# A diagonal LSTM over images: packed narrow diagonals, merged products, GpSimd left out of the steps, one chain a step ahead

## What was changed

No wait and no instruction of GpSimd is left in the steps: VectorE makes the low half of x and adds x to h. Once a block's last diagonal has at most 128 columns the add is one operation for the block. f\*c and i\*g become one product of twice the columns (f and i lie beside each other in `fio`, the cell and g in `cell_g`). For diagonals of up to 128 columns the sums of f, i and o share one PSUM bank with a slot each, a bias matmul goes into each gate, and ScalarE reads the three with one sigmoid; the banks alternate by step. One power of two scales all weights, where each gate had its own. Only chain 0 carries the left-hand column, and writes it and the coming row for both chains. The order of steps is chain 0 one step, then chain 0 and chain 1 in turn with chain 0 one step ahead (`LEAD = 1`). The normalisation stands behind the add, in one or two shares a block. The statistics of images 8 to 15 all come behind chain 0's first step. Left out of the diff: most of the removed lines, declarations, the DMA queue, the weight and bias set-up.

```diff
+def first_column(t):
+    return max(0, t - (W - 1)) * B
+
+def pixels(t):
+
+    return (min(t, H - 1) + 1) * B - first_column(t)
+
+def left(c, t):
+
+    return int(c == 0 and t < H - 1)
+
+def small(t):
+
+    return pixels(t) + left(0, t) <= SLOT
+
+def place(t):
+    for k, (t0, n, _, _) in enumerate(BLOCKS):
+        if t < t0 + n:
+            return k, t - t0
+
+def plan_units():
+
+    units = [(0, t) for t in range(LEAD)]
+    for t in range(STEPS - LEAD):
+        units += [(0, t + LEAD), (1, t)]
+    return units + [(1, t) for t in range(STEPS - LEAD, STEPS)]
+
+UNITS = plan_units()
+POS = {unit: u for u, unit in enumerate(UNITS)}
+LARGE = [0]
+for _c, _t in UNITS:
+    LARGE.append(LARGE[-1] + (not small(_t)))
+
+def shares(k):
+
+    return 1 if k == 0 or BLOCKS[k][3] <= NARROW else 2
+
+def shares_to(k):
+    return sum(shares(j) for j in range(k + 1))
+
+def share_at(k, i):
+
+    if k + 1 == NBLK or i >= shares(k + 1):
+        return None
+    each = B // shares(k + 1)
+    return i, i * each, each
+
+def adds_to(k):
+
+    return sum(1 if small(t0 + n - 1) else n for t0, n, _, _ in BLOCKS[:k + 1])
...
+        h_hi = sb("h_hi", [P, CH + 1, (H + 2) * B], F16)
+        h_lo = sb("h_lo", [P, CH + 1, (H + 2) * B], F16)
+        h_out = sb("h_out", [P, CH, B * (H + 1)], F32)
+        cell_g = sb("cell_g", [P, CH + 1, 2, B * (H + 1)], F32)
+        fio = sb("fio", [P, CH, 3, B * H], F32)
...
+            def split_low(c, k, part, first, count):
+                images = slice(first, first + count)
+                dve.wait_ge(s_xhi[c], shares_to(k - 1) + part + 1)
+                nc.vector.tensor_tensor(block_ap(x_lo[:, c, k % HBUF], k)[:, :, :, images],
+                                        block_ap(x_norm[:, c], k)[:, :, :, images],
+                                        block_ap(x_hi[:, c, k % HBUF], k)[:, :, :, images],
+                                        ALU.subtract).then_inc(s_xlo[c], 1)
+
+            def spread(column):
+                return column.unsqueeze(1).to_broadcast([P, CH, B])
+
+            def coming_row(flat, size, t):
+
+                start = B * (t + 1) + 1
+                return flat[:, start:start + 2 * (size - 1)].rearrange("p (c n) -> p c n", c=CH)[:, :, 0:B]
+
+            def coming_state(buf, t):
+                return coming_row(buf[:].rearrange("p c n -> p (c n)"), (H + 2) * B, t + 1)
+
+            def cell_update(u, c, t):
+                n, a = pixels(t) + left(c, t), first_column(t)
+                if 0 < t < H:
+                    dve.wait_ge(s_new, t)
+                if small(t):
+                    dve.wait_ge(s_read, u + 1)
+                else:
+                    dve.wait_ge(s_fig, LARGE[u + 1])
+                both = fio[:, c, 0:2, 0:n]
+                nc.vector.tensor_tensor(both, both, cell_g[:, c, :, a:a + n], ALU.mult).then_inc(s_prod, 1)
+                dve.wait_ge(s_prod, u + 1)
+                nc.vector.tensor_tensor(cell_g[:, c, 0, a:a + n], fio[:, c, 0, 0:n], fio[:, c, 1, 0:n],
+                                        ALU.add).then_inc(s_c, 1)
+                if left(c, t):
+                    nc.vector.tensor_tensor(coming_row(cell_g[:].rearrange("p c s n -> p (c s n)"), 2 * B * (H + 1), t),
+                                            spread(fio[:, c, 0, n - 1:n]), spread(fio[:, c, 1, n - 1:n]),
+                                            ALU.add).then_inc(s_new, 1)
+
+            def hidden(u, c, t):
+                n, a = pixels(t) + left(c, t), first_column(t)
+                tanh, o = cell_g[:, c, 1, a:a + n], fio[:, c, 2, 0:n]
+                h = h_columns(c, t, n)
+                hi, low = (buf[:, c, B + a:B + a + n] for buf in (h_hi, h_lo))
+                dve.wait_ge(s_tc, u + 1)
+                last = nc.vector.tensor_tensor(hi, o, tanh, ALU.mult)
+                if left(c, t):
+                    last = nc.vector.tensor_tensor(coming_state(h_hi, t), spread(o[:, n - 1:n]),
+                                                   spread(tanh[:, n - 1:n]), ALU.mult)
+                last.then_inc(s_hhi, 1)
+                nc.vector.tensor_tensor(h, o, tanh, ALU.mult).then_inc(s_h, 1)
+                dve.wait_ge(s_h, u + 1)
+                last = nc.vector.tensor_tensor(low, h, hi, ALU.subtract)
+                if left(c, t):
+                    last = nc.vector.tensor_tensor(coming_state(h_lo, t), spread(h[:, n - 1:n]),
+                                                   spread(hi[:, n - 1:n]), ALU.subtract)
+                last.then_inc(s_hlo, 1)
+
+            def add_x(c, t):
+                k, i = place(t)
+                t0, n, _, _ = BLOCKS[k]
+                here = x_raw[:, c, k % XBUF]
+                if not small(t0 + n - 1):
+                    m = pixels(t)
+                    out, h = step_columns(here, t, m), h_columns(c, t, m)
+                elif i + 1 == n:
+                    size = OFFSET[k + 1] - OFFSET[k]
+                    out, h = here[:, 0:size], h_out[:, c, 0:size]
+                else:
+                    return
+                nc.vector.tensor_tensor(out, out, h, ALU.add).then_inc(s_out[c], 1)
...
             def start(c):
...
                 group_stats(c)
-                block_arrived(c, 0)
                 normalise(c, 0, 0, B)
-                if c == 0:
-                    image_stats(B, NB - LATE, done=6)
-
-            run(start, step)
+                split_low(c, 0, 0, 0, B)
+
+            for n, by in enumerate((2.0 ** 14, 2.0 ** 3, 2.0 ** -8, 0.0)):
+                nc.vector.memset(ones[32 * n:32 * n + 32, :], by)
+            image_stats(0)
+            weight_scales()
+            split_bias()
+            for m in range(1, B):
+                image_stats(m)
+            start(0)
+            for u, (c, t) in enumerate(UNITS):
+                if (c, t) == (1, 0):
+                    start(1)
+                cell_update(u, c, t)
+                hidden(u, c, t)
+                add_x(c, t)
+                if u > 0:
+                    before, (k, i) = UNITS[u - 1][0], place(UNITS[u - 1][1])
+                    if share_at(k, i):
+                        split_low(before, k + 1, *share_at(k, i))
+                k, i = place(t)
+                if share_at(k, i):
+                    normalise(c, k + 1, *share_at(k, i)[1:])
+                if u < LEAD:
+                    for m in range(B + u * B // LEAD, B + (u + 1) * B // LEAD):
+                        image_stats(m)
...
+            def gates_small(u, c, t):
+                n, a = pixels(t) + left(c, t), first_column(t)
+                bank_g, bank_fio = banks[c][2 * (t % 2)], banks[c][2 * (t % 2) + 1]
+                act.wait_ge(s_pre[GT], u + 1)
+                nc.scalar.activation(cell_g[:, c, 1, a:a + n], bank_g[:, 0:n], ACT.Tanh, scale=down[:, 0:1])
+                act.wait_ge(s_pre[O], u + 1)
+                nc.scalar.activation(fio[:, c, :, 0:n],
+                                     bank_fio[:, 0:3 * SLOT].rearrange("p (g n) -> p g n", g=3)[:, :, 0:n],
+                                     ACT.Sigmoid, scale=down[:, 0:1]).then_inc(s_read, 1)
+
+            def gates_large(u, c, t):
+                n, a = pixels(t) + left(c, t), first_column(t)
+                for g, out, func in ((F, fio[:, c, 0, 0:n], ACT.Sigmoid), (I, fio[:, c, 1, 0:n], ACT.Sigmoid),
+                                     (GT, cell_g[:, c, 1, a:a + n], ACT.Tanh), (O, fio[:, c, 2, 0:n], ACT.Sigmoid)):
+                    act.wait_ge(s_pre[g], LARGE[u + 1] if g in (F, I) else u + 1)
+                    last = nc.scalar.activation(out, banks[c][g][:, 0:n], func, bias=bias[:, g:g + 1],
+                                                scale=down[:, 0:1])
+                    if g == GT:
+                        last.then_inc(s_fig, 1)
+                last.then_inc(s_read, 1)
+
+            def tanh_cell(u, c, t):
+                n, a = pixels(t) + left(c, t), first_column(t)
+                act.wait_ge(s_c, u + 1)
+                nc.scalar.activation(cell_g[:, c, 1, a:a + n], cell_g[:, c, 0, a:a + n], ACT.Tanh).then_inc(s_tc, 1)
...
+            for u, (c, t) in enumerate(UNITS):
+                if (c, t) == (1, 0):
+                    split_high(1, 0, 0, 0, B)
+                if small(t):
+                    gates_small(u, c, t)
+                else:
+                    gates_large(u, c, t)
+                if u > 0:
+                    before, (k, i) = UNITS[u - 1][0], place(UNITS[u - 1][1])
+                    if share_at(k, i):
+                        split_high(before, k + 1, *share_at(k, i))
+                tanh_cell(u, c, t)
...
+            def gate_sums(c, t):
+
+                if not small(t):
+                    return [banks[c][g][:, :] for g in range(G)]
+                bank_g, bank_fio = banks[c][2 * (t % 2)], banks[c][2 * (t % 2) + 1]
+                return [bank_fio[:, 0:SLOT], bank_fio[:, SLOT:2 * SLOT], bank_g[:, 0:SLOT],
+                        bank_fio[:, 2 * SLOT:3 * SLOT]]
+
```

(169 more changed lines are left out.)

214 lines of the change are left out of this document (68 added, 146 removed).

## What the kernel has to compute

```python
def _L0_conv_ref(x, w_is, b_is, w_ss, b_ss):
    xs = skew(x)                      # row i shifted right by i: [B,C,H,W+H-1]
    i_s = jnp.einsum('oi,bihw->bohw', w_is, xs) + b_is[None, :, None, None]

    def step(carry, ist):             # one diagonal, 127 of them in order
        h, c = carry
        h_shift = jnp.pad(h, ((0, 0), (0, 0), (1, 0)))[:, :, :-1]
        s_s = jnp.einsum('oi,bih->boh', w_ss[:, :, 0], h_shift) + jnp.einsum('oi,bih->boh', w_ss[:, :, 1], h) + b_ss[None, :, None]
        gates = ist + s_s
        ofi = jax.nn.sigmoid(gates[:, :3 * C])
        o, f, ig = (ofi[:, :C], ofi[:, C:2 * C], ofi[:, 2 * C:])
        g = jnp.tanh(gates[:, 3 * C:])
        c_new = f * c + ig * g
        h_new = o * jnp.tanh(c_new)
        return ((h_new, c_new), h_new)
    _, hs = lax.scan(step, (h0, c0), jnp.moveaxis(i_s, 3, 0))
    return unskew(jnp.moveaxis(hs, 0, 3), W)

# x: (16, 128, 64, 64) float32; _gn: group norm, 32 groups of 4 channels
x = x + _L0_conv_ref(_gn(x), w_is, b_is, w_ss, b_ss)
```

## Where the time went without the edit

| | before |
|---|---|
| median of 3 runs | 1215.13 us (1214.02 to 1215.55) |
| span of the profiled execution | 1213.7 us |
| TensorE (PE) busy | 1065.6 us, 88% |
| TensorE weight loads (PEld) busy | 723.2 us, 60% |
| VectorE (DVE) busy | 1118.0 us, 92% |
| ScalarE (ACT) busy | 708.9 us, 58% |
| GpSimd (POOL) busy | 489.4 us, 40% |
| chain that ended last, by engine | DVE 54%, PE 34%, issue 7%, ACT 2%, DMA 2% |

### Profiler output for the unedited kernel

How to read it: one execution, slowest core, us unless ns; L and a number is a source line. 1 busy time by engine, 2 the same in 40 slices (tenths; PEclk the granted TensorE clock), 3 DMA queues, 4 the chain that set the end, 5 groups by cost and what they waited for, 6 DMA issues and landing times.

```text
span 1213.7 us, 23678 instructions
## 1 busy us (share of the span) xinstructions
PE 1065.6 (88%) x9176; PEld 723.2 (60%) x9176; DVE 1118.0 (92%) x2538; ACT 708.9 (58%) x1469; POOL 489.4 (40%) x515
## 2 busy tenths in 40 slices
PE   0005778999999999999999999999999999999886
PEld 0005667887766655555444444555566678888776
DVE  8997999999999999999999888897989999999997
ACT  2005766666565555556565555565665666666788
POOL 2003344444445435444444344343534444444332
PEclk9999999999999999999999999999999999999997
DMA  9990211222211321303021211203022022111110
GB/s 363 406 391 24 72 49 58 66 75 83 93 61 41 109 77 42 126 1 130 26 106 41 90 64 63 92 26 109 2 100 92 10 75 75 66 59 49 52 43 29
DMA packets 28480, 107.20 MB, mean 88 GB/s; under 512 B 4048, under 2 KB 6736, under 8 KB 27344
## 3 DMA queue, kind: packets, MB, share of 16 engines
q1 hardware_dynamic: 28368, 105.69, 24.1%
HBM read 70.06 MB, written 35.62 MB: 87 GB/s over the span
## 4 chain that ended last, share of the span: by engine, by line
DVE 54%; PE 34%; issue 7%; ACT 2%; DMA 2%; POOL 0%; SPq 0%; DVEq 0%; POOLq 0%
PE gate L626 15%; DVE cell L415 8%; DVE act_g L412 7%; DVE x_norm L394 7%; DVE act_f L410 7%; DVE h_lo L446 5%; DVE h_hi L433 5%; DVE stats L315 4%; DVE h_out L438 4%; PE gate L629 4%; PE gate L630 4%; PE gate L612 4%; PE gate L614 4%; PE gate L613 4%; DVE h_lo L444 2%
## 5 line engine op out<-in xcount | busy, mean ns | idle before, releaser
L626 PE MATMUL gate<-h_hi,w_t 128*128 128x9 f16 (+63 forms) x4064 | 573.7, 275 | 34.4 <-DVE h_hi L435 16.8
L549 POOL TENSOR_TENSOR x_raw<-x_raw,h_out 128x9 f32<-128x9 f32 (+63 forms) x254 | 247.7, 975 | 526.9 <-DVE h_out L438 526.9
L626 PEld LDWEIGHTS gate<-h_hi,w_t 128*128 128x128 f16 x4064 | 329.8, 99 | 187.7 <-DVE h_hi L435 27.0
L530 POOL TENSOR_TENSOR x_lo<-x_norm,x_hi 128x144 f16<-128x144 f32 (+16 forms) x186 | 227.5, 1223 | 129.0 <-ACT x_hi L479 127.4
L493 ACT ACTIVATE act_i<-cell 128x9 f32<-128x9 f32 (+63 forms) x254 | 106.3, 418 | 294.3 <-DVE cell L415 293.4
L629 PE MATMUL gate<-h_lo,w_t 128*128 128x9 f16 (+63 forms) x1016 | 264.7, 276 | 15.3 <-DVE h_lo L446 14.0
L612 PE MATMUL gate<-x_hi,w_t 128*128 128x9 f16 (+63 forms) x1016 | 260.5, 275 | 9.3 <-POOL x_lo L540 9.3
L630 PE MATMUL gate<-h_lo,w_t 128*128 128x9 f16 (+63 forms) x1016 | 263.4, 275 | 0.0
L613 PE MATMUL gate<-x_hi,w_t 128*128 128x9 f16 (+63 forms) x1016 | 260.5, 275 | 0.0
L614 PE MATMUL gate<-x_lo,w_t 128*128 128x9 f16 (+63 forms) x1016 | 260.5, 275 | 0.0
L487 ACT ACTIVATE act_f<-gate,bias,down 128x9 f32<-128x9 f32 (+63 forms) x254 | 141.5, 557 | 107.6 <-PE gate L630 106.3
(11 more groups left out here) (50 smaller groups left out, 793.5 us busy)
## 6 DMA issues: line engine op xcount, KB each, us to landing
stage<-in_x SPq DMA_DIRECT2D x64, 512.0 KB, 11.0
x_raw<-in_x_diag SPq DMA_DIRECT2D x4, 1024.0 KB, 5.0
out_diag<-x_raw SPq DMA_DIRECT2D x4, 1024.0 KB, 4.0
x_raw<-in_x_diag SPq DMA_DIRECT2D x4, 960.0 KB, 4.8
out_diag<-x_raw SPq DMA_DIRECT2D x4, 960.0 KB, 4.6
x_raw<-in_x_diag SPq DMA_DIRECT2D x4, 896.0 KB, 4.6
out_diag<-x_raw SPq DMA_DIRECT2D x4, 896.0 KB, 6.2
x_raw<-in_x_diag SPq DMA_DIRECT2D x4, 832.0 KB, 4.3
```

Of the source, the lines that this page charges most:

```text
L549: nc.gpsimd.tensor_tensor(here, here, h, ALU.add).then_inc(s_out[c], 1)
L626: nc.tensor.matmul(out[g], w_t[:, l, g, part, :], high_of[part], start=False, stop=False)
```

## Timing with the edit

Change in run time: -1.2%.

The kernel after takes 1200.16 us (median of 4 runs, 1199.98 to 1200.35), the one before 1215.07 us: a ratio of 0.9878, 95% interval 0.9866 to 0.9890, or 14.9 us less. The span of the profiled execution fell from 1213.7 to 1198.1 us.

The account below looks back on a forecast made before the run. TensorE was taken to bound wide diagonals, VectorE and its waits narrower ones. From 1215 us, gains of 1, 13, 3 and 6 and costs of 11 and 2 gave 1205 us, 1186 to 1226 for eight in ten.

Parts of the forecast that it names:

- the reason named first: Narrower diagonals: VectorE and its waits set the pace; beside GpSimd's split the cell sum takes 0.87 us, an equal-sized product 0.26.
- Wide steps: Wide diagonals: TensorE sets the pace, 36 matmuls a step stay, one left-hand column of chain 1 goes; about 1 us gain.
- Middle steps: 23 steps of 230 to 330 us: nearly no gain, 4.3 us each by matmuls, TensorE 94% busy already; 3 us.
- Growing narrow steps: Some 40 growing steps of the two chains: 0.3 to 0.4 us less each, 13 us gain.
- The step of 2.7 us at 105 columns: One chain's step at 105 columns: about 2.7 us after the change, from 0.26 us an operation, against 3.07 before.
- the risk that was named as the strongest for a slower kernel: Some 50 middle-width steps: empty tanh wait and bunched normalise and split work cost 0.4 us each, 1226 us; slower 0.20.
- Last steps and end: 32 last steps gain 0.2 us each, 6 us; chain 1's last two steps in a row cost 2 us.
- Start: Start: statistics no longer fill the group statistics' waits, second half comes behind a whole first step; costs 11 us.

## Review

### Why the prediction came out right, and which of its steps failed

The kernel was forecast at 1205 us: gains of 1 us in the wide steps, 13 in the growing narrow ones, 3 in the middle ones and 6 in the last, costs of 11 us at the start and 2 at the end. It took 1200.16 us, inside the range of 1186 to 1226. The direction was right, and so was the reason named first, but the number came out near because misses of 5 to 11 us in both directions cancelled. What each stage gained is counted below where both kernels have done as many steps.

**The main cause.** VectorE no longer runs beside GpSimd. With the split of x and the sum with x put back on GpSimd, all else left as changed but for a second half of h_out that spares VectorE waits for GpSimd's sum, the kernel took 1214.43 us: 14.3 of the 14.9 us were gone, though VectorE had fewer instructions. With the sum alone put back it took 1216.48 us. Beside GpSimd an h_lo operation of 16 columns lasted 0.83 us instead of 0.17, and an h_hi operation of 312 columns 1.49 us instead of about 0.5. In the steps from 224 to 368 columns the mean cell sum fell from 985 ns in the kernel before to 476 ns. The Trainium skill states this in SBUF — State Buffer, section "SBUF: two separate sides": a VectorE operation with two SBUF inputs, or in a mode that uses both ports, and a GpSimd operation take one shared port pair as an exclusive lock, for a whole instruction. The trace agrees for the operations with two tensor inputs. Those with one were held up too: x_norm, 384 operations of the same shapes in both kernels, lasted 534 ns on the mean before and 434 ns after, and one of 256 columns beside GpSimd 2.32 us instead of 0.52. No run shows in which mode it works.
```profile
L394 DVE TENSOR_SCALAR x_norm<-x_raw,mean,rstd 128x80 f32<-128x80 f32 (+11 forms) x384 | 183.3, 534 | 0.0
```
```profile
L350 DVE TENSOR_SCALAR x_norm<-x_raw,mean,rstd 128x80 f32<-128x80 f32 (+11 forms) x384 | 140.2, 434 | 0.0
```

**Other parts, each taken back alone.** f\*c and i\*g as two products: 1209.84 us, 9.7 us more. Without packing the narrow diagonals: 1207.96 us, 7.8 more. Without the step ahead: 1202.48 us, 2.3 more. These and the 14.3 make more than 14.9. One reason is that the change also has costs, 4.9 us of them at the start; for the rest the parts must depend on each other, and how was not tried.

**Wide steps, forecast to gain 1 us: right.** They gained 0.3 us from 368 growing columns, over 512, to 296 falling ones. TensorE sets their pace: an operation more for VectorE left a step of 488 to 504 columns at 7.66 us.

**Middle steps, forecast to gain 3 us and nothing above: failed, and it is the largest miss.** The 3 us were for the 23 steps of 230 to 330 us, up to 288 columns, and there the size was fair: 4.4 us from 224 to 288 columns. The next 20 steps, from 288 to 368 columns, gained 9.2 us, and the sum had no term for them. The step that failed is reading TensorE's busy share (94% up to 330 us, 97% behind) as a limit nearly reached. A busy share takes in the time that a matmul needs to finish, as TensorE's timeline after shows, start and duration:
```profile
362.32 0.30 PE L600 MATMUL gate<-h_lo,w_t 128*128 128x320 f16 x1
362.46 0.30 PE L602 MATMUL gate<-h_lo,w_t 128*128 128x320 f16 x1
362.59 0.30 PE L600 MATMUL gate<-h_lo,w_t 128*128 128x320 f16 x1
```
One starts every 0.137 us and each counts 0.30, so gaps of up to 0.16 us show as busy. Start to start, 36 matmuls of 320 columns are 4.9 us, near the mean step of the kernel after (4.88 us from 288 to 328 columns); the kernel before took 5.29 us there, 8% more, at 97% busy. The Trainium skill warns of this in Perfetto Trace Analysis, section "Identifying the Most-Contended Engine": matmul busy time is no measure of how near TensorE is to its limit. The trace agrees, with these numbers.

**Growing narrow steps, forecast to gain 13 us: failed.** From the third diagonal up to 224 columns they gained 4.2 us. The step of 2.7 us at 105 columns was well estimated: from 72 to 136 columns the kernel after took 2.68 us a step on the mean. What failed was its partner: 3.07 us was a heavy step of the kernel before, with three x_norm operations and a held-up sum in it, and not the mean, which was 2.73 us over the same 16 steps. The taken-back parts show gains here too (4.7 us worse with GpSimd back, 2.4 without packing, 3.6 with two products, each corrected for its start), 10.7 us together, so some 6 us were lost to something or the parts overlap. The likeliest cause is the empty wait for the cell's tanh, the risk that was named as the strongest for a slower kernel: VectorE's idle time ahead of h_hi rose from 6.8 to 18.4 us in these steps, while its busy time fell from 144.1 to 129.3 us. That was not tried by itself. The step ahead is not the cause: without it these steps gained 4.4 us.

The groups of h_hi in this stretch, before (103.1 to 256.4 us) and after (110.6 to 262.5), with busy time, mean and idle time ahead:
```profile
L433 DVE TENSOR_TENSOR h_hi<-act_o,act_i 128x17 f16<-128x17 f32 (+27 forms) x55 | 15.4, 280 | 6.8 <-ACT act_i L493 6.5 <-issue 0.3
```
```profile
L398 DVE TENSOR_TENSOR h_hi<-fio,cell_g 128x8 f16<-128x8 f32 (+54 forms) x55 | 15.9, 288 | 18.4 <-ACT cell_g L487 18.4
```

**Last steps and end, forecast to gain 6 us and cost 2: right in size, taken together.** Behind the diagonal of 160 columns the kernel after gained 3.3 us, the end included. Packing was needed for it: without it the kernel lost 2.3 us there against the one before. The end did cost something: the last step, chain 1's second in a row, has its h_hi 2.03 us behind the one ahead of it (1193.35 to 1195.38), where in the kernel before it was 1.17 us (1209.86 to 1211.03). Behind the last h_hi it was 2.7 us in both kernels.

**Start, forecast to cost 11 us: right in kind, too large.** It cost 6.0 us by the third diagonal. With the statistics put back into the waits the kernel took 1195.28 us, 4.9 us less.

Against these the forecast was 5.0 us too dark for the start and 10.6 too dark for the middle, 8.8 us too bright for the growing narrow steps, and within 1 us in the rest. That it came within 5 us is cancelling, and so in part luck.

### What to carry to other kernels

Where an operation of VectorE has an uneven duration for its size, look at what GpSimd runs at that moment; work given to GpSimd "for free" can cost VectorE more than doing it would (the sum with x of 328 columns took VectorE 0.49 us, and on GpSimd it delayed one h_lo operation alone by 0.66 us). Judge TensorE's reserve by the starts of its matmuls, not by its busy share. Take the mean of a whole block of steps as the price of a step, and put work that nobody waits for into the waits, at the start as in the steps.

### What the runs showed of the hardware that was not expected

- What GpSimd takes over can cost VectorE more than it saves: with the sum with x on GpSimd VectorE had 100.6 us of work less and was yet busy for 1022.8 us instead of 987.9. The sum alone on GpSimd (252.7 us busy in the whole kernel) made it slower (1216.48 us) than the sum and the split together (433.7 us busy, 1214.43 us).
- A VectorE operation that starts with GpSimd's is not always the one held up: at 365.86 us the product of 321 columns ran its usual 0.48 us 0.02 us behind the split's start, and the next operation, the cell sum, paid (1.80 us instead of 0.48).
- In the profiled run of the kernel after TensorE's granted clock was 0.50 (1.2 of 2.4 GHz) from 27 to 122 us, after 28 matmuls from 20 to 23 us and none from there to 51 us. The traces of the other kernels hold no clock record before 115 us at the earliest, so the 1.00 that they show there is no measured level. The run was no slower for it: 1199.98 us, where the other three took 1200.01 to 1200.35 us.
